# Edge sum of a relational GNN layer: one-hot comparisons in pairs, with the lane numbers read from SBUF instead of PSUM

### What does this kernel compute?

```python
def _L1_gnn_ref(h, weight, w_comp, root_weight, bias, src, dst, rel_type):
    W = (w_comp @ weight.reshape(B, I * O)).reshape(R, I, O)      # 8 relations, 4 bases
    proj = jnp.einsum('ni,rio->nro', h, W)
    msg = proj[src, rel_type]
    agg = jax.ops.segment_sum(msg, dst, num_segments=h.shape[0])
    out = h @ root_weight + agg + bias
    return jax.nn.relu(out)
```

### Which lines change?

`hot` is made for two groups at once: one comparison of 128x512 elements at every even group, instead of one of 128x256 at every group. Its first input is `lane` in SBUF, where it was a copy of `lane` in PSUM; the copy and its semaphore go. The freed bank lets `psV` have 8 banks instead of 4 (`BK`), `hot` holds the same 8 groups as 4 pairs, the add lags by 4 groups instead of 3, and the no-op ahead of the comparison goes.

```diff
-LAG = 3
+LAG = 4
...
-                BK = 4
-                HR = 8
+                BK = 8
...
-                hot = sb("hot", [P, HR, GT, W], fp32)
+                hot = sb("hot", [P, BK // 2, 2 * GT, W], fp32)
                 idxs = sb("idxs1", [P, GPL, GT], i32)
                 psV = ps("psV1", [P, BK, 512])
-                psC = ps("psC1", [P, 512])
-                laneP = psC[:, 0:W]
...
                             k, b = GPL * i + s, s % BK
-                            pe.wait_ge(hot_ready, k + 1)
+                            if s % 2 == 0:
+                                pe.wait_ge(hot_ready, (GPL // 2) * i + s // 2 + 1)
                             if there(k - BK):
                                 pe.wait_ge(l1_added, k - BK + 1)
                             pe.wait_ge(l1_gathered[s], 16 * GT * (i + 1))
                             for j in range(GT):
-                                ins = nc.tensor.matmul(psV[:, b, 0:W], G[:, s, j, :], hot[:, s % HR, j, :],
+                                ins = nc.tensor.matmul(psV[:, b, 0:W], G[:, s, j, :], hot[:, b // 2, (s % 2) * GT + j, :],
...
                         def select(i, s):
-                            k = GPL * i + s
-                            if there(k - HR):
-                                dve.wait_ge(summed, k - HR + 1)
-                            dve.nop(nofuse=True)
-                            nc.vector.tensor_tensor(hot[:, s % HR, :, :], laneP.unsqueeze(1).to_broadcast([P, GT, W]),
-                                                    relc[:, bass.ds(k * GT, GT)].unsqueeze(2).to_broadcast([P, GT, W]),
+                            k, b = GPL * i + s, s % BK
+                            if there(k - BK):
+                                dve.wait_ge(summed, k - BK + 2)
+                            nc.vector.tensor_tensor(hot[:, b // 2, :, :], lane[:, :].unsqueeze(1).to_broadcast([P, 2 * GT, W]),
+                                                    relc[:, bass.ds(k * GT, 2 * GT)].unsqueeze(2).to_broadcast([P, 2 * GT, W]),
                                                     ALU.is_equal).then_inc(hot_ready, 1)
...
                         for s in range(0, LEAD, QD):
                             indices(0, s)
-                        nc.vector.tensor_copy(laneP, lane[:, :]).then_inc(lane_ready, 1)
-                        dve.wait_ge(lane_ready, 1)
 
                         def step(i, s):
                             k = GPL * i + s
                             if s % QD == 0 and not (isinstance(k, int) and k + LEAD >= NGRP):
                                 indices(i + (s + LEAD) // GPL, (s + LEAD) % GPL)
-                            select(i, s)
+                            if s % 2 == 0:
+                                select(i, s)
                             if there(k - LAG):
                                 add(k - LAG, (s - LAG) % BK)
                         rounds(dve, step)
```

More of the change, by code:

```diff
@@ L1081, in gnn @@
         hot_ready = sem("hot_ready")
-        lane_ready = sem("lane_ready")
         summed = sem("summed")
         l1_added = sem("l1_added")
-        sum_sems = [l1_consts, lane_ready, l1_idx_ready, *l1_gathered, hot_ready, summed, l1_added]
+        sum_sems = [l1_consts, l1_idx_ready, *l1_gathered, hot_ready, summed, l1_added]
         def sum_edges(tag):
```

### Where does the old version spend its time?

One profiled execution on the slowest core, in us unless ns is written; L12 is line 12 of the kernel. 1 busy time (PEld: TensorE's weight loads), 2 busy tenths in 40 slices (PEclk: granted clock), 3 DMA queues, 4 the chain that ended last, 5 costly groups with the idle time before them and its releaser, 6 DMA issues. The chain is left out here.

```text
span 8428.4 us, 103996 instructions
## 1 busy us (share of the span) xinstructions
PE 5073.1 (60%) x23198; PEld 3748.4 (44%) x23198; DVE 3119.2 (37%) x6784; ACT 719.8 (9%) x1038; POOL 6030.0 (72%) x6304
## 2 busy tenths in 40 slices
PE   4777888877877788788794333333333333333333
PEld 3555555555555555555443333333333333333333
DVE  6555555555555555555551111111111111111111
ACT  2111111111111111111140000000000000000000
POOL 2777777777777777777606777777777777777776
PEclk8999888899899988988895555555555555555555
DMA  5333333333333333333442212222212121212123
GB/s 174 97 98 98 98 96 98 98 98 97 96 98 98 97 97 98 98 97 97 112 191 86 53 52 53 52 53 52 53 52 53 52 53 52 53 52 53 52 53 73
DMA packets 417444, 691.21 MB, mean 82 GB/s; under 512 B 129569, under 2 KB 221801, under 8 KB 416786
## 3 DMA queue, kind: packets, MB, share of 16 engines
q0 software_dynamic: 200704, 411.44, 19.6%
q1 hardware_dynamic: 216690, 279.20, 11.0%
HBM read 617.04 MB, written 73.09 MB: 82 GB/s over the span
## 5 line engine op out<-in xcount | busy, mean ns | idle before, releaser
L1130 POOL DMA_INDIRECT hT<-proj_tab,idxs x3136 | 2966.1, 946 | 1209.3 <-issue 955.8
L559 POOL DMA_INDIRECT G<-p_tab,idxs x3136 | 3024.7, 965 | 1069.2 <-issue 952.0
L1144 PE MATMUL psV<-hot,hT 128*128 128x64 f32 x6272 | 1522.1, 424 | 2418.5 <-DMA hT<-proj_tab,idxs 2418.5
L1144 PEld LDWEIGHTS psV<-hot,hT 128*128 128x128 f32 x6272 | 1396.2, 327 | 2545.0 <-issue 2117.7
L662 DVE TENSOR_TENSOR_SCAN R<-mk,R,psM 128x512 f32<-128x512 bf16 x784 | 1003.4, 1280 | 1548.0 <-PE psM L587 954.1
L1178 DVE TENSOR_TENSOR aggT<-psV,aggT 128x64 f32 x784 | 176.6, 225 | 3326.4 <-PE psV L1144 3317.2
L576 PE MATMUL psZ<-ident,G 128*128 128x128 f32 x3136 | 507.1, 286 | 813.8 <-DMA G<-p_tab,idxs 813.4
L587 PE MATMUL psM<-Z,w 128*128 128x512 f32 x1568 | 965.6, 702 | 0.0
L581 PE MATMUL psZ<-oh,Qw 65*128 65x512 f32 x1568 | 888.1, 650 | 4.0 <-DVE oh L652 4.0
L603 PE MATMUL psE<-E,O 128*128 128x64 f32 x6272 | 851.2, 283 | 0.3 <-DVE E L673 0.3
L603 PEld LDWEIGHTS psE<-E,O 128*128 128x128 f32 x6272 | 840.1, 208 | 0.6 <-DVE E L673 0.5
(11 more groups left out here) (89 smaller groups left out, 1480.5 us busy)
## 6 DMA issues: line engine op xcount, KB each, us to landing
mk<-marks SPq DMA_DIRECT2D x392, 256.0 KB
G<-p_tab,idxs POOLq DMA_INDIRECT x3136
pl<-marks SPq DMA_DIRECT2D x392, 128.0 KB, 3.5
proj_tab<-pb SPq DMA_DIRECT2D x98, 512.0 KB, 2.6
hT<-proj_tab,idxs POOLq DMA_INDIRECT x3136, 2.5
Qw<-q_tab SPq DMA_DIRECT2D x784, 32.0 KB
p_tab<-pq SPq DMA_DIRECT2D x14, 448.0 KB, 3.1
q_tab<-pq SPq DMA_DIRECT2D x14, 448.0 KB, 4.1
```

The lines of the kernel that those rows point to most:

```text
L559: pool.indirect_dma_start(G[:, s, j, :], None, p_tab, bass.IndirectOffsetOnAxis(ap=idxs[:, s, j:j + 1], axis=0)).then_inc(gathered[s], 16)
L1130: pool.indirect_dma_start(G[:, s, j, :], None, proj_tab, bass.IndirectOffsetOnAxis(ap=idxs[:, s, j:j + 1], axis=0)).then_inc(l1_gathered[s ...
L1144: ins = nc.tensor.matmul(psV[:, b, 0:W], G[:, s, j, :], hot[:, s % HR, j, :], start=j == 0, stop=j == GT - 1)
```

### How fast was the old version?

| | us |
|---|---|
| time, median of 3 runs (8426.02 to 8433.38) | 8430.27 |
| the profiled execution: its own time | 8430.27 |
| the profiled execution: span | 8428.4 |

### Faster or slower?

Change in run time: +0.62%.

| | before | after |
|---|---|---|
| time, us, median of 4 runs each | 8431.83 (8426.02 to 8435.62) | 8487.31 (8470.14 to 8489.51) |
| ratio after / before | | 1.0062, 95% interval 1.0044 to 1.0080 |
| profiled execution, us: its own time, span | 8430.27, 8428.4 | 8471.45, 8469.6 |
| POOL busy us in the sum stage | 2966.1 | 3014.8 |

The change makes the kernel 0.62% slower, 55 us by the medians. The profiled execution is one of the quicker of after, 41 us above the one of before.

What follows compares the result with a forecast made beforehand. GpSimd's indirect gathers, one every 1.25 us, were taken to bound the summing stage. 8430 us plus 8 us held behind adds and 39 us behind index copies gave about 8475 us, range 8428 to 8540 us.

Steps and rivals of the forecast that it cites:

- GpSimd's gathers set the pace of the stage: Relational layer's summing stage: 3136 indirect gathers, one starting every 1.25 us; TensorE waits for their DMA and VectorE idles.
- Halving the number of comparisons is worth nothing: VectorE in the summing stage: removing 392 of 784 one-hot comparisons, off the path, gains nothing.
- The hold's length, read from layer 0: Comparison with both inputs in SBUF: holds GpSimd until 0.29 us after its start at 256 elements, estimated 0.54 us at 512.
- How many gathers would be hit: Summing stage: 196 comparisons behind an add and 196 behind the index copy hold gathers, for 8 us and 39 us.
- the term of the copies: Comparisons behind the index copy: start at the gather's own start, hold 0.2 us as a mean over 196 cases, 39 us.
- that of the adds: Comparisons behind an add alone: start 0.50 us ahead of a gather, hold it 0.04 us in 196 cases, 8 us.
- The other side: Summing stage: comparisons miss almost all gather starts, time stays at 8430 us; chance of ending within 0.2% was 0.29.

### Why was the prediction right?

The prediction was 8475 us in 8428 to 8540 us, slower with chance 0.67. Measured were 8487.31 us, 0.62% slower.

**The main cause.** The comparison's first input moved from PSUM to SBUF, so both of its inputs are in SBUF, and a GpSimd gather that starts 0.05 to 0.56 us behind the start of such a comparison is held until that point. In the trace after, this holds some 170 of the 3136 gathers, for 54 us in all; the median times differ by 55 us. With the changed kernel's pairs and lag kept (its PSUM banks cut back to 4) and only that input put back into PSUM, the kernel took 8417.9 us, against 8420.4 us before and 8470.3 us with the whole change, on one chip. The comparisons were as long and stood in much the same places there, 185 of 389 of them less than 0.56 us ahead of a gather, and none held one.

**GpSimd's gathers set the pace of the stage: right.** The prediction had one start each 1.25 us, with TensorE and VectorE waiting for them. In the profiled executions on one chip the stage's gathers take 3010.9 us with the change and 2959.1 us with the input in PSUM, 51.8 us more, and the median times differ by 52.4 us (8470.3 against 8417.9). So the delays of the gathers reached the end in full.

**Halving the number of comparisons is worth nothing: right.** VectorE spent 271.0 us on them instead of 332.5 us, and with the pairs kept and the input in PSUM the kernel took 0.9997 of the time before (0.9987 to 1.0006).

**The hold's length, read from layer 0: right to 0.02 us.** Layer 0 has a comparison of 256 elements with both inputs in SBUF. Call reach the time from the comparison's start to the point until which a gather is held. There a gather was held until 0.29 us after the comparison had begun, and a reach of 0.54 us was estimated for 512 elements; the traces show 0.55 to 0.57 us. The 0.02 us are in the width: the estimate took 666 ns for 512 elements, from another operation of layer 0, and the new comparison takes 692 ns. The kernel before with only the input moved, 256 elements wide, again shows 0.29 to 0.30 us, and costs 10 us.

The Trainium skill states in "SBUF — State Buffer", section "Who interferes with whom", that a VectorE instruction with two SBUF inputs contends with a GpSimd instruction that reads SBUF, and one with at most one SBUF input outside its two-port modes does not. Both halves agree with the runs: the same comparison of 0.69 us held gathers up to 0.51 us with two SBUF inputs and none with one. The same section of the Trainium skill reports that a tensor-tensor operation did not stall a DMA, and infers that this is because descriptor generation needs the write interface. Here the measurement decides otherwise for indirect gathers, 1.46 us instead of 0.94 us. Which part of a gather's work is held, no run here shows.

**How many gathers would be hit: right in kind, a little low in size.** The prediction split the 392 comparisons into those behind an index copy, 0.2 us each, and those behind an add, 0.04 us each. The trace has 0.27 us each (51.5 us over 192) and 0.013 us each (2.5 us over 197). So the sum was 54 us where 47 was forecast: the term of the copies was 12 us too small, and that of the adds 5 us too large. The 0.2 us were a guess between nothing and the full hold, since the one place read had the comparison starting with the gather. In the trace after, 140 of the comparisons behind a copy start some 0.2 us ahead of the gather and hold it for 0.37 us as a mean. Nearly all others are the first step of the loop, one in four, where the comparison comes behind the gather's start and holds nothing. That the two cases average near the guessed 0.2 us is in part luck. Behind an add the comparison stands 0.58 us ahead as a median, not 0.50 us as at the place read, and so mostly out of reach. Since a hold is a reach less a distance, its mean follows from the distribution of distances, not from one example. With comparison and copy swapped, the cost fell from 50 to 21 us. Nearly all that was left was in the loop's first step, where the comparison then stood 0.11 us ahead of the gather at the place read.

**The other side.** The prediction's strongest case for no change was that almost all comparisons miss the gathers' starts. Those behind an add mostly did, with 31 hits of 197; those behind a copy did not, with 140 of 192.

**What stays open.** Whether a gather is held to the very end of the comparison or only until its reads are done can't be told: the reach is 0.13 us less than the comparison's recorded length at both widths (0.69 and 0.56 us, 0.42 and 0.29 us), which fits a gather that wants SBUF only 0.13 us after its recorded start as well as an earlier release. The profiled executions differ by 41 us only: from the 54 us of holds go some 6 us, as the gathers that were not held took 943.8 ns where they took 945.7 ns before, and 7 us, as the stage began earlier (4456.5 us against 4463.7 us). Both differences show in layer 0 too, which the change does not touch, and their cause is not known. The first profiled execution of the changed kernel took 8471 us, 16 us less than three of its four timed runs (8487 to 8490 us); no trace of one of those was taken, so it is not known where these 16 us lie.

### What carries over to other kernels?

Before cutting the work of an engine that idles, ask what its instructions do to the engine that sets the pace: where GpSimd issues gathers back to back, keep one input of a comparison such as this in PSUM (no gather held, 50 us less here), or start it right after a gather has started (in the changed kernel the comparisons of the loop's first step come 0.3 us behind a gather's start as a median, and 47 of 48 held nothing). A stage elsewhere in the same trace that already runs such a pair of instructions prices the change in advance: take the reach of the hold from it, then the distance between the two starts in the stage to be changed. A wider instruction reaches further, so two narrow ones can be the cheaper (10 us against 50 us here).

### What did the runs show of the hardware?

- The hold depends on the order of the starts, with a sharp edge. In the four traces with both inputs in SBUF, each of the 458 gathers that started from 0.05 us to nearly the reach behind a comparison was held (one at 0.05 us took 1.46 us). In all 21 cases in which the gather started less than 0.045 us behind, it was the comparison that was lengthened, by 0.03 to 0.07 us, and the gather kept its 0.94 us. With the input in PSUM, 16 pairs as close (in the kernel before) lengthened neither.
- Of its whole 0.94 us, a gather contends only near its start. Four comparisons of 256 elements that began 0.01 to 0.02 us after a gather took 433 to 448 ns instead of 426, and those that began 0.035 us or more after it were not lengthened at all, at either width (256 and 512 elements).
- In the first step of VectorE's loop, its first instruction comes some 0.4 us late with no releaser shown (idle 0.60 us ahead of the index copy instead of 0.20, or 0.41 us ahead of the comparison instead of none). With the copy first, this moved the comparison past the gather's start (no hold); with the comparison first, to 0.11 us ahead of it (0.45 us held).
